# Routed-expert layer: order of vector work in the token groups, block row numbers read a pair ahead, and one statistics set moved

**Profiler page.** The page is one execution under the profiler, slowest core; times in us unless marked ns, Lnnn a source line. Parts: engine busy times, 40 slices in busy tenths (PEclk is TensorE's granted clock), DMA queues, the critical chain, the costliest instruction groups (busy, mean ns, idle before and its releaser), DMA issues.

```text
span 341.4 us, 7797 instructions
## 1 busy us (share of the span) xinstructions
PE 311.3 (91%) x2190; PEld 277.8 (81%) x2190; DVE 270.1 (79%) x1101; ACT 191.5 (56%) x424; POOL 205.9 (60%) x241
## 2 busy tenths in 40 slices
PE   2878899999999989999999999999989999989980
PEld 1455788779798879888898999999989999888770
DVE  1886779766889898975799877777779989689786
ACT  1044686547465454545454655566546588568573
POOL 4049640746678867886566444547566866766670
PEclk9989999899999999999999999999999999999997
DMA  6978530211292111163267544448997988885963
GB/s 211 390 248 267 135 64 0 96 36 64 71 248 67 64 64 66 65 177 114 98 204 233 141 139 132 138 128 188 255 198 182 252 194 186 223 231 157 346 207 123
DMA packets 31383, 54.63 MB, mean 160 GB/s; under 512 B 4880, under 2 KB 22544, under 8 KB 31344
## 3 DMA queue, kind: packets, MB, share of 16 engines
q1 hardware_dynamic: 23136, 29.82, 29.6%
q0 software_dynamic: 8208, 24.32, 25.1%
HBM read 29.73 MB, written 24.40 MB: 159 GB/s over the span
## 4 chain that ended last, share of the span: by engine, by line
PE 46%; DVE 24%; POOL 8%; DMA 8%; issue 6%; ACT 5%; SPq 2%; DVEq 0%; ACTq 0%; POOLq 0%
PE bank L1121 13%; PE bank L1152 7%; PE bank L1004 7%; POOL rows_in L590 4%; PE bank L1028 4%; PE bank L988 3%; PE bank L877 3%; PE bank L1085 3%; DMA stage<-rows_in 2%; DMA xs<-rows_out 2%; DVE htlo L1458 2%; DVE xs L1249 2%; DMA xs<-x 2%; DVE mix L1452 2%; DVE bx L1473 2%
## 5 line engine op out<-in xcount | busy, mean ns | idle before, releaser
L648 POOL DMA_INDIRECT rows_out<-stage,place x71 | 69.6, 980 | 54.0 <-ACT stage L823 38.0
L590 POOL DMA_INDIRECT rows_in<-x,slot x64 | 64.9, 1014 | 44.8 <-DVE slot L1364 28.3
L1121 PE MATMUL bank<-w1hi,bx 128*128 x284 | 64.2, 347 | 2.4 <-DVE bx L1473 1.6
L1121 PEld LDWEIGHTS bank<-w1hi,bx 128*128 128x128 f32 x284 | 48.3, 188 | 3.6 <-issue 3.5
L805 ACT ACTIVATE stage<-bank 128x384 f32<-128x384 f32 (+1 forms) x36 | 17.5, 487 | 40.3 <-PE bank L1121 40.2
L823 ACT ACTIVATE stage<-bank,weight 128x256 f32<-128x256 f32 x71 | 30.1, 470 | 14.9 <-PE bank L1152 14.7
L1121 PE MATMUL bank<-w1lo,bx 128*128 x142 | 36.3, 337 | 0.0
L1473 DVE TENSOR_TENSOR bx<-bank,bx 128x512 fp32r<-128x512 f32 (+1 forms) x36 | 24.5, 684 | 11.4 <-ACT bx L747 10.9
L1004 PE MATMUL bank<-xthi,ws1hi 128*128 128x512 f32 x96 | 31.9, 413 | 0.0
L1028 PE MATMUL bank<-ws2hi,hthi 128*128 128x256 f32 x96 | 28.4, 296 | 3.6 <-DVE htlo L1458 2.2
L1004 PE MATMUL bank<-xtlo,ws1hi 128*128 128x512 f32 x96 | 30.3, 398 | 0.0
(11 more groups left out here) (251 smaller groups left out, 870.7 us busy)
## 6 DMA issues: line engine op xcount, KB each, us to landing
stage<-rows_in SPq DMA_DIRECT2D x71, 133.0 KB, 2.8
xs<-rows_out POOLq DMA_DIRECT2D x12, 512.0 KB, 7.2
xs<-x SPq DMA_DIRECT2D x8, 512.0 KB, 8.0
out<-xs SPq DMA_DIRECT2D x7, 512.0 KB, 3.9
stage<-w_t SPq DMA_DIRECT2D x8, 384.0 KB, 4.0
rows_in<-clear SPq DMA_DIRECT2D x16, 133.0 KB
rows_out<-stage,place POOLq DMA_INDIRECT x71, 3.6
stage<-w_t SPq DMA_DIRECT2D x2, 512.0 KB, 4.0
```

The costliest lines, as they stand in the source:

```text
L590: pool.indirect_dma_start(rows_in[0:E * CAP, :], bass.IndirectOffsetOnAxis(slot[:, q * G + t, k:k + 1], 0), x2[q % 2][:, t, :], None).then ...
L648: pool.indirect_dma_start(rows_out[:, :], bass.IndirectOffsetOnAxis(place[:, 2 * j + b:2 * j + b + 1], 0), by[j % 4][:, b * C:(b + 1) * C] ...
L1121: mm = pe.matmul(bank_h[j % 2][:, b, 0:F], bx[j % 2][:, (2 * b + k) * P:(2 * b + k + 1) * P], w[:, bass.ds(e, 1), k, :], start=(a == 0), s ...
```

**Old kernel.**

| what | value |
| --- | --- |
| median of 3 runs | 342.96 us (341.58 to 343.09) |
| the profiled execution: own time, span | 343.29 us, 341.4 us |
| busy: PE, DVE, ACT, POOL | 311.3, 270.1, 191.5, 205.9 us |
| first gate matmul (L988) of groups 4, 5, 6, 7 | 115.35, 132.75, 148.79, 165.93 us |
| pairs of blocks in the even part of the expert stage (L1121) | 187.69, 191.71, 195.75, 199.76 us |
| PE busy in 249 to 285 us | 35.69 of 36 us |
| PE busy in 285 to 306 us | 19.12 of 21 us |

**Reference program.**

```python
def reference(x, w_qkv, w_conv1, gate_w, W1, W2, Ws1, Ws2):      # x: 2 x 2048 x 256, float32
    # attention by one agent vector per batch, then a layer norm
    x = layernorm(x + agent_tok * agent_v)
    # 8 experts of hidden size 192, the two best for each token, and one shared MLP of 384
    scores = softmax(xf @ gate_w.T)
    top_vals, top_idx = top_k(scores, 2)
    h = einsum('td,ehd->teh', xf, W1);  y, g = split(h, 2)
    eo = einsum('teh,edh->ted', y * silu(g), W2)
    z = einsum('te,ted->td', w_dense, eo) + gated_mlp(xf, Ws1, Ws2)
    return layernorm(x + z)
```

**Modification.** Group stage: in group 0 the low parts of the next rows (`rows_lo`) come ahead of the token shift and of the additions; in groups 2 to 5 the fourth of the four additions of attention to group g+2 is issued behind the two additions of the shared MLP's result; and GpSimd waits for the finished root of group q+2 before it subtracts a weight piece. Expert stage: SyncE reads a pair's row numbers before it waits for the buffer; the statistics of group 4, its root and its scaling go one step later; and the weights of the last two pairs are computed at the end of their step.

```diff
@@ -318,8 +318,8 @@
 
         NEWTONS = [(0, 2 * G), (2 * G, 4 * G), (4 * G, 5 * G), (5 * G, 6 * G), (6 * G, 7 * G), (7 * G, NT)]
         MEASURED = {19: (0, 0), 20: (0, 1), 21: (1, 0), 22: (1, 1), 24: (2, 0), 25: (2, 1), 27: (3, 0), 28: (3, 1),
-                    30: (4, 0), 31: (4, 1), 36: (5, 0)}
-        SCALED = {24: 0, 30: 1, 33: 2}
+                    31: (4, 0), 32: (4, 1), 36: (5, 0)}
+        SCALED = {24: 0, 30: 1, 34: 2}
         FINISHED = {25: (0, 0), 26: (0, 1), 27: (1, 0), 28: (1, 1), 31: (2, 0), 32: (2, 1), 33: (3, 0), 34: (3, 1),
                     35: (4, 0), 36: (4, 1)}
         STATS = [(q, h) for q in range(NG) for h in range(2)]
@@ -433,35 +433,41 @@
 
                 return sp.value_load(brow[0:1, b:b + 1], min_val=0, max_val=ROWS - P)
 
-            def load_rows(j, known=None):
+            def rows_of(j):
+
+                return [row_of(b) for b in range(2 * j, 2 * j + width(j))]
+
+            def load_rows(j, rows):
 
                 if j >= 4:
                     sp.wait_ge(s_bxp, j - 3)
                     sp.wait_ge(s_to, (j - 4) // 2 + 1)
-                for b in range(2 * j, 2 * j + width(j)):
-                    r = known[b] if known else row_of(b)
-                    sp.dma_start(xq[j // 2 % 2][:, b % 4], rows_in[bass.ds(r, P), :]).then_inc(s_ld[j % 4], 16)
+                for b, r in enumerate(rows):
+                    sp.dma_start(xq[j // 2 % 2][:, (2 * j + b) % 4], rows_in[bass.ds(r, P), :]).then_inc(s_ld[j % 4], 16)
 
             sp.wait_ge(s_wlo, PIECES)
             for n in range(2):
                 sp.wait_ge(s_sc[n], 16 * K * G * ((FULL_AFTER + 1 - n) // 2))
             sp.wait_ge(s_tbl, 1)
             for j in range(4):
-                load_rows(j)
-            known = {b: row_of(b) for b in range(8, FULL)}
+                load_rows(j, rows_of(j))
+            known = [rows_of(j) for j in range(4, FULL // 2)]
             pads = {4: range(0, 1), 6: range(1, 5), 7: range(5, E)}
             sp.wait_ge(s_ends, 1)
             for j in range(4, FULL // 2):
                 for e in pads.get(j, ()):
                     r = sp.value_load(zrow[0:1, e:e + 1], min_val=0, max_val=ROWS - P)
                     sp.dma_start(rows_in[bass.ds(r, P), :], clear[:]).then_inc(s_pad, 16)
-                load_rows(j, known)
+                load_rows(j, known[j - 4])
+            sp.wait_ge(s_tbl, 2)
+            rows = rows_of(FULL // 2)
             for n in range(2):
                 sp.wait_ge(s_sc[n], 16 * K * G * NP)
             sp.wait_ge(s_pad, 16 * (IDLE + E))
-            sp.wait_ge(s_tbl, 2)
             for j in range(FULL // 2, PAIRS):
-                load_rows(j)
+                load_rows(j, rows)
+                if j + 1 < PAIRS:
+                    rows = rows_of(j + 1)
 
             results = rows_out[0:DUMMY].rearrange("(k b p j) c -> k b p j c", k=K, b=B, p=P)
 
@@ -593,6 +599,7 @@
                 if q == 0:
                     rough_rstd(2)
                 elif q < 5:
+                    pool.wait_ge(s_rs, 2 * (q + 2) + 2)
                     low(5 + q)
 
             results = rows_out[0:DUMMY].rearrange("(k b p j) c -> k b p j c", k=K, b=B, p=P)
@@ -615,7 +622,7 @@
 
             ADDS = {12: (0, 0), 13: (1, 0), 14: (0, 1), 16: (1, 1), 17: (2, 0), 19: (2, 1), 20: (3, 0), 22: (3, 1), 24: (4, 0),
                     26: (4, 1), 29: (5, 0), 31: (5, 1)}
-            ROUGH = {21: 0, 27: 1, 30: 2}
+            ROUGH = {21: 0, 27: 1, 31: 2}
 
             def scale_and_shift(n):
 
@@ -1526,17 +1533,19 @@
                     product(g, 2)
                 if g == 0:
                     hidden_lo(0, 2)
+                    rows_lo(1)
                     token_shift(1)
-                    layer_norm(after, range(0, 2))
+                    layer_norm(after, range(G))
                 if g > 1 and after < NG:
-                    layer_norm(after, range(2, G))
+                    layer_norm(after, range(2, G - 1))
                 if g:
                     hidden_lo(g, 2)
-                rows_lo(g + 1)
-                if g == 0:
-                    layer_norm(after, range(2, G))
+                if g:
+                    rows_lo(g + 1)
                 for u in range(2):
                     add_routed_input(g, u)
+                if g > 1 and after < NG:
+                    layer_norm(after, range(G - 1, G))
 
             rows_lo(0)
             token_logits(1, range(0, 6))
@@ -1591,7 +1600,7 @@
                     if j % 2:
                         destinations(j // 2)
                 if (j := at(0)) is not None:
-                    if j % 2:
+                    if j % 2 and j < PAIRS - 1:
                         weights(j // 2)
                     vec.wait_ge(s_bsg, j + 1)
                     used = width(j)
@@ -1610,6 +1619,8 @@
                         ins = vec.tensor_tensor(high[0:HR, 2], bank_t[HR:P, 1], high[HR:P, 2].bitcast(F32), ALU.subtract)
                     ins.then_inc(s_bht, 1)
 
+                if i == PAIRS - 1:
+                    weights(i // 2)
                 if i == 4:
                     rows_of(1)
                 if i == 1:
```

**Estimate beforehand.** The prediction took TensorE to bound both changed stages. From 343 us it added 6.5 for the group stage and took off 0.5 for other group parts and 3.8 for the expert stage: about 345.2 us, range 339.5 to 349 us.

**After the run.** Run time went up by 2.7%.

The changed kernel takes 352.22 us (median of 10 runs, 349.81 to 354.32) against 342.87 us before; the ratio is 1.027, with a 95% interval of 1.023 to 1.031. It is slower by 9.35 us and lies above the stated range. The span of the profiled execution went from 341.4 to 350.4 us.

A forecast was written before the change was run, and what follows sets the result against it.

The forecast's parts named there:

- The step that was mis-sized: Group stage, groups 3 to 6: late squares delay the scatters; about 18.4 us each, in sum 6 to 7 us more.
- moved the last scatters: GpSimd in groups 3 to 6: squares done at about 152.5 us instead of 149.7 us move the last four scatters by 2.4 us.
- The other group parts: Group stage: earlier low rows and small root operations no longer beside a weight piece give back at most 1 us.
- The expert stage: Expert stage: three terms give a gain of 4 us in sum, entered as 3.8 us.
- a loss in the tail left open: Tail: it may keep some of the expert stage's 4 us gain; no size given.
- the row numbers read ahead: Expert stage: reading a pair's row numbers ahead gains about 1 us.
- the statistics: Expert stage: the later statistics remove a 1.6 us wait and its echo, about 2.2 us.
- moving the last weights: End of the expert stage: computing the last weights elsewhere takes away 1.1 us.
- The way to the other side: Group stage: freed root work hides the later squares, leaving the expert gain, about 339 us; faster by over 0.5% had chance 0.25.

**Why the direction was right and the size was not.**

**The main cause is one moved addition.** In groups 2 to 5 the last of the four additions of attention, 0.48 us of VectorE, went behind the two additions of the shared MLP's result. Put back alone in the changed kernel, it brings 352.2 us down to 337.8 us; moved alone in the kernel before, it takes that from 342.2 to 352.8 us. The result additions can only end some 0.9 us after the next group began on TensorE. So the four squares, which wait for the last addition, end 3.7 us into the group instead of 0.9 us. GpSimd reads them after four of its eight scatters; there it stood still for 19.6 us in five places, of which one, 1.9 us in group 1, was there before the change. ScalarE may write the next rows only when the eighth scatter has left their buffer, at 11.7 us into the group instead of 9.2 at the boundary from group 5 to 6, and TensorE waited for them 2.95, 1.68, 2.06 and 1.99 us in groups 3 to 6. That GpSimd's place in this chain is what counts, and not the late addition itself, is shown by a kernel that kept it late and moved only GpSimd's wait from after the fourth to after the sixth scatter: 338.5 us, with groups 3 to 6 at 65.5 us, as with the addition put back.

GpSimd took nothing of its queue past the waiting instruction, although the four scatters behind it had their data. The Trainium skill, "PSUM — Partial Sum Buffer", section "Engine vs sequencer instructions", says that the queues of ScalarE, VectorE and GpSimd are strict FIFO; the trace agrees, with 5.07 us of standstill ahead of scatters whose row numbers were long there.

**The step that was mis-sized: the group stage, forecast at 18.4 us for each of groups 3 to 6 and 6.5 us more in all; it was 11.98 us more, 78.99 us in place of 67.01 us.** These 5.5 us, and 2.0 us in the tail that the sum had left open, less 0.7 us that the first stretch and the expert stage gave beyond their terms, are the distance from the forecast 345.2 us to the measured 352.2 us. The prediction moved the last scatters by 2.4 us, which puts the next rows at 9.2 + 2.4 = 11.6 us into the group: they came at 12.66, 11.82, 11.77 and 11.69 us (before the change at 9.39, 9.91, 9.33 and 9.24 us; the 9.91 us of group 4 were set by VectorE's small steps and not by a scatter). From these rows to the next group its 18.4 us leave 6.8 us. Measured were 7.79, 6.85, 7.53 and 8.88 us. Three things make up most of the difference:

- The clock. Behind the three waits of 1.99 us and more TensorE's granted clock fell to 0.50 in three of four groups, for about 3 us. With small matmuls filling the wait the clock stayed at 1.00 and these stretches were 2.6 us shorter in sum. The kernel before says the same: at the clock 1.00 it took 6.88, 6.88 and 7.90 us from the rows to the next group in groups 3, 5 and 6, where the changed kernel took 7.79, 7.53 and 8.88 us. The prediction had counted every matmul at the full clock. The total of the kernel with the small matmuls was no shorter, 352.7 us, since ScalarE's rows came 3.3 us later in sum behind the root; so the 2.6 us are read from stretches and not from a total.
- Before group 7 come eight row transposes of the first blocks, 1.04 us, which the prediction left out of its 18.4 us for group 6. They were there before the change too: group 6 took 17.14 us.
- In group 3 the rows came 3.51 us behind the start of the last scatter, in groups 4 to 6 after 2.67, 2.62 and 2.55 us. Why it took longer in group 3 stays open.

Four times 18.4 us is 73.6 us, 6.6 us more than the 67.0 us of before. (The first gate matmuls of groups 4 and 5 before the change are at 115.19 and 132.58 us, not at 115.35 and 132.75 us, so its groups took 16.2 to 17.4 us and not 16.0 to 17.4 us. The sum hardly moves.) The rows started 1.5 us later in sum than forecast and what follows them took 3.9 us more, which gives the measured 79.0 us. So the forecast named the chain, and the price of letting TensorE idle in it was missing from its sum.

**The other group parts were said to give back at most 1 us, with 0.5 us in the sum.** They give more, but only where the scatters are in time. With all of the change but the late addition the kernel takes 337.8 us, and with its expert part alone 340.6 us: 2.8 us. The profiles put 0.9 us of it in group 0, where the low rows go first (16.43 us in place of 17.36), though group 1 is then 0.7 us longer, and 1.2 us in group 4 (16.22 in place of 17.38). There the root's small steps no longer run beside a weight piece on GpSimd. In the changed kernel itself the hold brought nothing: without it, 351.5 us.

**The expert stage was forecast 3.8 us shorter, with a loss in the tail left open.** Up to the last pair's transposes it was 4.26 us shorter, as the pairs now follow each other every 4.02 to 4.06 us where two waits stood before:

```profile
248.07 0.66 PE L1085 MATMUL bank<-ident,stage 128*128 128x128 f32 x4 [0.55 <-DMA stage<-rows_in]
299.67 0.96 PE L1121 MATMUL bank<-w1hi,bx 128*128 x4 [1.56 <-DVE bx L1473]
```

At the first, two pairs were 5.59 us apart, so 1.6 us went, with about 1 us forecast for the row numbers read ahead. From the pair before the second to the last pair's transposes it was 2.5 us, with 2.2 us forecast for the statistics. Which part of the edit removed which wait is read from the traces; the parts were not tried apart. The expert part alone took the kernel to 340.6 us, a ratio of 0.988 (0.982 to 0.995) to the kernel before. One step of it failed: moving the last weights was to remove a wait of TensorE of 1.1 us, and at this place, behind the last pair's transposes, 0.9 us stayed. So the 4.26 us hold nothing of this term, and that they lie near the forecast 3.8 us is in part luck: the two other terms were larger than forecast.

The tail gave back 2.00 us. There VectorE came to the results of the last groups before their DMA had landed. Its waits in the changed kernel's tail:

```profile
327.72 0.69 DVE L1642 TENSOR_TENSOR xs<-xs,x 128x512 f32<-128x512 f32 x1 [0.74 <-DMA x<-rows_out]
330.62 0.69 DVE L1642 TENSOR_TENSOR xs<-xs,x 128x512 f32<-128x512 f32 x1 [2.21 <-DMA x<-rows_out]
```

Before, one wait of 0.55 us stood there. That these 2.95 us are the 2.00 us lost is an argument from the traces and not shown. With the same expert part the tail lost 0.9 us in the kernel with the addition put back, with 2.4 us of such waits, and 1.3 us in the kernel with the expert part alone, with 2.7 us of them.

**The way to the other side** was that roots freed from the weight pieces would make the scatters early enough to hide the late squares, for 339 us. They could not: GpSimd's wait stands between two scatters, so an earlier start only makes the wait longer, and the squares come when the result additions let them. In the changed kernel group 2's scatters started at 94.10 us instead of 95.04 us and then waited 2.6 us.

**What to carry to other kernels.**

When work moves later, follow its semaphore to the reader's place in the reader's own order, and count all that stands behind that place; an instruction of 0.48 us cost 10 to 14 us here because half of each group's scatters queued behind its result. If a wait must stay in the middle of a queue, place it behind as much ready work as the buffers allow: two scatters were enough. And price a new idle time on TensorE by its length plus the matmuls that follow at half the clock.

**What the runs showed of the hardware.**

- TensorE stood idle for 2.06 us in group 5, and the clock then was at 1.2 GHz for about 3 us, although the engine was at work again; in group 4, with 1.68 us of idle time, it stayed at 2.4 GHz. With twenty-eight small matmuls in each wait it was 1.00 through all four groups, with 1.77 us of idle time left in group 4 and 1.30 us in group 5. The Trainium skill, "TensorE: Matmul & The Clock Gate", section "What's actually happening", calls the throttled clock the default that activity releases; the trace agrees, 0.50 behind the idle time and 1.00 with fillers.
- Small VectorE steps took four times as long beside a weight piece on GpSimd. Group 4 of the kernel before:

```profile
122.35 0.63 DVE L1258 TENSOR_TENSOR rn<-vareps,rn 128x4 f32<-128x4 f32 x1
123.02 0.66 DVE L1260 TENSOR_SCALAR rn<-rn 128x4 f32<-128x4 f32 x1
123.71 0.65 DVE L1262 TENSOR_TENSOR rstd<-rough,rn 128x4 f32<-128x4 f32 x1
```

The piece, from GpSimd's timeline:

```profile
122.87 2.82 POOL L546 TENSOR_TENSOR w2rlo<-stage,w2rhi 128x256 fp32r<-128x256 f32 x4
```

The same steps with the piece held back, in the kernel without the late addition:

```profile
121.38 0.16 DVE L1265 TENSOR_TENSOR rn<-vareps,rn 128x4 f32<-128x4 f32 x1
121.58 0.17 DVE L1267 TENSOR_SCALAR rn<-rn 128x4 f32<-128x4 f32 x1
121.79 0.16 DVE L1269 TENSOR_TENSOR rstd<-rough,rn 128x4 f32<-128x4 f32 x1
```

Four columns of work take 0.65 us instead of 0.16 us. Each step seems to wait for one 256-column part of the piece, about 0.7 us (2.82 us for four); that is not shown, and the first of these steps began 0.52 us ahead of the piece.
